# Gamma-weighted row sums moved into the edge stage of a graph layer with layer norms

## The diff under test

VectorE forms the gamma-weighted row sums of x (`xg`) piece by piece and those of the messages as one more column of `sums`, which then has 50 columns. Each centred piece of x is written to DRAM (`plain`), then gets beta added in SBUF. In the tile stage the plain x comes back from DRAM by tile for GpSimd's add; the row sum of the product is formed from the columns, PE has no beta pass, and the rows are divided anew: gamma 8 rows on GpSimd and 9 on VectorE (before 11 and 6), output 12 rows on ScalarE and 5 on VectorE (before 14 and 3). The gather ring has 10 places in place of 12.

```diff
-TG = 12
+TG = 10
-S = H + 1
+S = H + 2
-OC = 14
+OC = 12
-GA = 11
+GA = 8
...
+            def keep(p):
+                lo, hi = p * CJ, (p + 1) * CJ if p < PIECES - 1 else XJ
+                sp.wait_ge(s_xd, p + 1)
...
+                sp.dma_start(plain_v[:, lo:hi, :], xc[:, lo:hi, :]).then_inc(s_xw[p % RING], 16)
...
+            def source(k, f):
+                if f >= QRING:
+                    sp.wait_ge(s_y, k - (QRING - 1))
+                sp.dma_start(x_q[f % QRING], plain_v[:, bass.ds(k * CJ, CJ), :]).then_inc(s_xq[f % QRING], 16)
...
-                    nc.gpsimd.tensor_tensor(y_t[q], y_t[q], xc[:, bass.ds(k * CJ, CJ), :], ALU.add).then_inc(s_y, 1)
+                    pool.wait_ge(s_xq[(f - 1) % QRING], nth(k, f - 1, QRING, 16))
+                    nc.gpsimd.tensor_tensor(y_t[q], y_t[q], x_q[(f - 1) % QRING], ALU.add).then_inc(s_y, 1)
...
+            def project(lo, n, m, part, done=None):
+                if part == 0:
+                    dve.wait_ge(s_xd, n + 1)
+                    dve.wait_ge(s_mv, done)
...
+                    V.tensor_tensor(p_gx, xc[:, bass.ds(lo, XP), :], p_gc.broadcast_to([P, XP, H]), ALU.mult).then_inc(s_gx, 1)
+                elif part == 1:
+                    dve.wait_ge(s_gx, 2 * m + 1)
+                    V.reduce_sum(xg[:, bass.ds(lo, XP), :], p_gx, axis=AX_X).then_inc(s_xg, 1)
+                elif part == 2:
+                    dve.wait_ge(s_xg, 2 * m + 1)
+                    V.tensor_tensor(p_gx[:, 0:CJ - XP, :], xc[:, bass.ds(lo + XP, CJ - XP), :],
+                                    p_gc.broadcast_to([P, CJ - XP, H]), ALU.mult).then_inc(s_gx, 1)
+                else:
+                    dve.wait_ge(s_gx, 2 * m + 2)
+                    V.reduce_sum(xg[:, bass.ds(lo + XP, CJ - XP), :], p_gx[:, 0:CJ - XP, :], axis=AX_X).then_inc(s_xg, 1)
+
+            def shift(p):
+                lo, hi = p * CJ, (p + 1) * CJ if p < PIECES - 1 else XJ
+                dve.wait_ge(s_xw[p % RING], 16 * (p // RING + 1))
+                dve.wait_ge(s_gx, 2 * (p + 1) if p < PIECES - 1 else 2 * (p + 2))
+                V.tensor_tensor(xc[:, lo:hi, :], xc[:, lo:hi, :], bet[:, :, :].broadcast_to([P, hi - lo, H]), ALU.add).then_inc(s_xb, 1)
...
+                V.tensor_tensor(p_gx[:, 0:C, :], msg[:, :, :], p_gc.broadcast_to([P, C, H]), ALU.mult).then_inc(s_gm, 1)
...
+                V.reduce_sum(rhs[:, :, H + 1:S], p_gx[:, 0:C, :], axis=AX_X).then_inc(s_mv, 1)
...
-                    V.reduce_sum(vsum[h][:, :, :], y_t[q], axis=AX_X).then_inc(s_vs, 1)
...
+                    V.tensor_tensor(p_vr[:, a * CJ:b * CJ, :], agg_all[:, (r + a) * CJ:(r + b) * CJ, H + 1:S],
+                                    p_rt[h][:, a * CJ:b * CJ, :], ALU.mult).then_inc(s_vr, b - a)
...
+                    V.tensor_tensor(p_vx[h][:, a * CJ:b * CJ, :], xg[:, bass.ds(k * CJ, (b - a) * CJ), :],
+                                    p_vr[:, a * CJ:b * CJ, :], ALU.add).then_inc(s_vx, b - a)
...
+                    V.tensor_tensor(vsum[q], p_vx[h][:, i * CJ:(i + 1) * CJ, :], rs[f % 2][:, 0:CJ, :],
+                                    ALU.mult).then_inc(s_vs, 1)
...
-                    mm(row_z(w, a, b), ones[:, :], bet_k[:, :, :].broadcast_to([BK, b - a, H]), start=True, stop=False)
-                    mm(row_z(w, a, b), identf[:, :], xc[:, bass.ds(k * CJ + a, b - a), :], start=False, stop=False)
+                    mm(row_z(w, a, b), identf[:, :], xc[:, bass.ds(k * CJ + a, b - a), :], start=True, stop=False)
```

More of the change, by code:

```diff
@@ L59 @@
 CA = 10
+XP = 9
 TRING = 4
+QRING = 2
+KEPT = 5
+SHIFT = 7
+PIECES = NCH - PEEL + 1
 NST = XJ // CJ
@@ L64 @@
 ARENA = 14744
-BK = 65
 assert NST * CJ == XJ
@@ L74 @@
 SET_PHASE = 10
-SET_VTS = 42
-SET_TOTAL = 48
+SET_VTS = 34
+SET_TOTAL = 40
 TRAIL = 9
 FIRST = 13
-OC = 14
+OC = 12
 OC_END = (8, 0)
-GA = 11
+GA = 8
 ZRING = 3
@@ L89, in gnn_resnorm @@
                 gamma, beta, out):
+    plain = nc.dram_tensor("plain", (P * XJ, H), F32, kind="Internal").ap()
     sums = nc.dram_tensor("sums", (SUM_ROWS, S), F32, kind="Internal").ap()
@@ L166, in gnn_resnorm @@
         zdiff = carve3(ZK, ZW, BF16)
-        tri = carve(C * P)
+        tri = carve(C * P, BF16)
         ident = carve(P, BF16)
@@ L171, in gnn_resnorm @@
         edge = carve(ZK)
-        types = carve(NZ)
-        nodes = carve(ZW)
+        types = carve(NZ, BF16)
+        nodes = carve(ZW, BF16)
         w1s = carve(A * H, parts=A * R_ATTR)
@@ L177, in gnn_resnorm @@
         pair = [carve(NZ, BF16, parts=NZ) for _ in range(3)]
-        edge_end = at[0]
+        xg_at = at[0]
+        xg = carve3(XJ, 1)
         at[0] = 0
@@ L185, in gnn_resnorm @@
         sq = carve3(2 * CJ, H)
+        vsum = [carve3(CJ, 1) for _ in range(TRING)]
+        x_q = [carve3(CJ, H) for _ in range(QRING)]
+        assert at[0] <= xg_at
         gam = sb("gam", [P, 1, H], F32)
@@ L193, in gnn_resnorm @@
         mean_w = sb("mean_w", [P, P], F32)
-        ones = sb("ones", [BK, P], BF16)
-        bet_k = sb("bet_k", [BK, 1, H], BF16)
         ss = sb("ss", [P, 2 * CJ, 1], F32)
@@ L198, in gnn_resnorm @@
         rs = [sb(f"rs{n}", [P, 2 * CJ, 1], F32) for n in range(2)]
-        bet_part = sb("bet_part", [P, 1, H], BF16)
-        vsum = [sb(f"vsum{n}", [P, CJ, 1], F32) for n in range(2)]
         ps = [ctx.enter_context(nc.psum_tensor(f"ps{n}", [P, 2, 512], F32)) for n in range(4)]
@@ L206, in gnn_resnorm @@
         p_agg = ps[2][:, 0, :]
-        p_xs = ps[2][:, 1, 0:CJ].rearrange("p (j k) -> p j k", k=1)
-        p_ms = ps[2][:, 1, 32:32 + C].rearrange("p (j k) -> p j k", k=1)
+        p_gx = ps[2][:, 1, 0:XP * H].rearrange("p (j k) -> p j k", k=H)
+        p_xs = ps[2][:, 1, XP * H:XP * H + CJ].rearrange("p (j k) -> p j k", k=1)
+        p_ms = ps[2][:, 1, XP * H + CJ:XP * H + CJ + C].rearrange("p (j k) -> p j k", k=1)
+        p_gc = ps[2][:, 1, 512 - H:512].rearrange("p (j k) -> p j k", k=H)
+        assert XP * H + CJ + C <= 512 - H
         p_look = [ps[3][:, n, :] for n in range(2)]
@@ L212, in gnn_resnorm @@
         p_rm = ps[ZRING][:, 0, 128:128 + 2 * CJ].rearrange("p (j k) -> p j k", k=1)
+        p_vr = ps[ZRING][:, 1, 64:64 + 2 * CJ].rearrange("p (j k) -> p j k", k=1)
+        p_vx = [ps[ZRING][:, 1, 128 + 64 * n:128 + 64 * n + 2 * CJ].rearrange("p (j k) -> p j k", k=1) for n in range(2)]
         p_rt = [ps[ZRING][:, n, 0:2 * CJ].rearrange("p (j k) -> p j k", k=1) for n in range(2)]
@@ L261, in gnn_resnorm @@
         s_xd = sem("s_xd")
+        s_xw = [sem(f"s_xw{r}") for r in range(RING)]
+        s_xb = sem("s_xb")
+        s_xq = [sem(f"s_xq{r}") for r in range(QRING)]
+        s_gx = sem("s_gx")
+        s_xg = sem("s_xg")
+        s_gm = sem("s_gm")
+        s_mv = sem("s_mv")
         s_agg = [sem(f"s_agg{q}") for q in range(TRING)]
         s_out = [sem(f"s_out{q}") for q in range(TRING)]
-        s_rm, s_rt, s_t, s_y, s_q1, s_q2, s_ss, s_sd, s_rs, s_u, s_v, s_vs, s_pv, s_z, s_o, s_op = (
+        s_rm, s_rt, s_t, s_y, s_q1, s_q2, s_ss, s_sd, s_rs, s_u, s_v, s_vs, s_z, s_o, s_op = (
             sem(n) for n in ("s_rm", "s_rt", "s_t", "s_y", "s_q1", "s_q2", "s_ss", "s_sd", "s_rs", "s_u", "s_v", "s_vs",
-                             "s_pv", "s_z", "s_o", "s_op"))
+                             "s_z", "s_o", "s_op"))
         s_gam, s_vd = sem("s_gam"), sem("s_vd")
+        s_vr, s_vx = sem("s_vr"), sem("s_vx")
         block = ctx.enter_context(nc.Block())
@@ L293, in turns @@
                 body(n, n, lambda lag, n=n: n >= lag)
-            with eng.Fori(0, (NST - TPEEL) // UNROLL) as i:
+            with eng.Fori(0, (NST - TPEEL) // UNROLL - 1) as i:
                 for k in range(UNROLL):
                     body(i * UNROLL + (TPEEL + k), TPEEL + k, lambda lag: True)
-            for n in range(NST, NST + LAST):
+            for n in range(NST - UNROLL, NST + LAST):
                 body(n, n, lambda lag, n=n: n - lag < NST)
@@ L330, in _ @@
                 sp.dma_start(sums_p[:, n * CLEAR_J * S:(n + 1) * CLEAR_J * S], clear).then_inc(s_zero, 16)
+            plain_v = plain.rearrange("(p j) c -> p j c", p=P)
+            def keep(p):
+                lo, hi = p * CJ, (p + 1) * CJ if p < PIECES - 1 else XJ
+                sp.wait_ge(s_xd, p + 1)
+                if p >= RING:
+                    sp.wait_ge(s_xw[p % RING], 16 * (p // RING))
+                sp.dma_start(plain_v[:, lo:hi, :], xc[:, lo:hi, :]).then_inc(s_xw[p % RING], 16)
             for k in range(NCH - PEEL):
@@ L341, in _ @@
                 sp.dma_start(xc[:, lo:lo + CJ, :], x_v[:, lo:lo + CJ, :]).then_inc(s_xp[k % RING], 16)
+                if k >= KEPT:
+                    keep(k - KEPT)
             load(NCH - 1)
@@ L346, in _ @@
             sp.dma_start(xc[0:REST, NJ, :], x[NJ * P:N, :]).then_inc(s_x, 16)
+            for p in range(NCH - PEEL - KEPT, PIECES):
+                keep(p)
             sums_v = sums[0:NJ * P, :].rearrange("(p j) c -> p j c", p=P)
             out_v = out[0:NJ * P, :].rearrange("(p j) c -> p j c", p=P)
```

(139 more changed lines are left out.)

## The program it belongs to

```python
gate = silu(edge_attr @ W1.T + b1) @ W2.T + b2
gate = gate + adapt_logit                     # from the types of both ends
cw = where(distances < 6, 0.5 * (cos(pi * distances / 6) + 1), 0)
mj = node_mult[dst]
msg = gate * h[dst] * (cw * mj)[:, None]
agg = segment_sum(msg, src, N)
tot = segment_sum(mj, src, N)
agg = agg / clip(tot, 1e-8)[:, None]
x1 = h + agg
ref = (x1 - mean(x1)) / sqrt(var(x1) + eps) * gamma + beta
out = _layernorm(h + ref)
```

## Where the time went without the edit

| | us |
|---|---|
| median of 3 runs (lowest, highest) | 878.81 (878.17, 879.05) |
| profiled execution: time, span | 880.43, 878.6 |
| PE busy | 644.8 (73%) |
| VectorE (DVE) busy | 611.6 (70%) |
| ScalarE (ACT) busy | 484.4 (55%) |
| GpSimd (POOL) busy | 721.3 (82%) |

### Its profile

One profiled execution on the slowest core, in us unless ns is written; L12 is line 12 of the kernel. 1 busy time (PEld: TensorE's weight loads), 2 busy tenths in 40 slices (PEclk: granted clock), 3 DMA queues, 4 the chain that ended last, 5 costly groups with the idle time before them and its releaser, 6 DMA issues. The chain is left out here.

```text
span 878.6 us, 13548 instructions
## 1 busy us (share of the span) xinstructions
PE 644.8 (73%) x3490; PEld 504.7 (57%) x3490; DVE 611.6 (70%) x2092; ACT 484.4 (55%) x1404; POOL 721.3 (82%) x544
## 2 busy tenths in 40 slices
PE   0557766778777777668678577578319999999996
PEld 0447656767667667567567577568205544454453
DVE  5574866667766666667656456456248999999995
ACT  0545544544554445445544344333117999999997
POOL 7778888888888888888888877876659999999993
PEclk9986776666667666886755566565559999999999
DMA  7996544444444444444444343432253555554532
GB/s 246 417 405 173 107 86 67 80 76 86 86 87 85 87 73 75 75 86 86 87 85 86 52 86 50 60 60 14 11 158 120 189 183 183 175 186 169 183 114 114
DMA packets 76096, 106.47 MB, mean 121 GB/s; under 512 B 36978, under 2 KB 55938, under 8 KB 74242
## 3 DMA queue, kind: packets, MB, share of 16 engines
q1 hardware_dynamic: 40416, 94.75, 32.1%
q0 software_dynamic: 34496, 9.96, 15.5%
q10 hardware_dynamic: 1122, 1.04, 0.4%
HBM read 61.92 MB, written 43.79 MB: 120 GB/s over the span
## 5 line engine op out<-in xcount | busy, mean ns | idle before, releaser
L442 POOL DMA_INDIRECT sums<-arena x196 | 311.2, 1588 | 71.0 <-issue 57.9
L428 POOL DMA_INDIRECT arena<-in_table,arena x196 | 192.8, 984 | 59.7 <-issue 50.6
L912 PE MATMUL ps<-arena 128*128 128x196 bf16 x784 | 131.2, 358 | 98.5 <-ACT arena L500 98.2
L925 PEld LDWEIGHTS ps<-arena 128*128 128x128 f32 x980 | 171.5, 265 | 11.5 <-DVE arena L754 2.6
L912 PEld LDWEIGHTS ps<-arena 128*128 128x128 bf16 x784 | 109.0, 144 | 112.9 <-ACT arena L500 105.1
L925 PE MATMUL ps<-arena 128*128 128x49 f32 x980 | 164.7, 341 | 2.5 <-DVE arena L754 2.5
L500 ACT ACTIVATE arena<-arena 128x512 bf16<-128x512 int32 x196 | 129.7, 711 | 26.7 <-DMA arena<-in_attr 14.4
L565 ACT ACTIVATE arena<-ps,rs 128x48 f32<-128x48 f32 x624 | 125.1, 370 | 0.2 <-DVE arena L846 0.2
L507 ACT ACTIVATE arena<-ps,arena 128x512 bf16<-128x512 f32 x49 | 33.6, 686 | 146.7 <-PE ps L870 146.7
L700 DVE SCALAR_TENSOR_TENSOR arena<-arena 128x128 f32<-128x128 int32 x196 | 99.7, 546 | 0.0
L683 DVE SCALAR_TENSOR_TENSOR ps<-arena,ps 128x196 f32<-128x196 f32 x196 | 74.6, 422 | 35.2 <-PE ps L912 35.2
(11 more groups left out here) (105 smaller groups left out, 1087.5 us busy)
## 6 DMA issues: line engine op xcount, KB each, us to landing
sums<-xc SPq DMA_DIRECT2D x14, 1372.0 KB, 23.2
out<-arena SPq DMA_DIRECT2D x45, 408.0 KB, 2.4
xc<-in_x SPq DMA_DIRECT2D x44, 408.0 KB, 4.4
arena<-in_src_row SPq DMA_DIRECT2D x49, 256.0 KB, 3.3
arena<-sums SPq DMA_DIRECT2D x45, 220.5 KB, 2.7
arena<-sums SPq DMA_DIRECT2D x45, 196.0 KB, 2.6
arena<-in_attr SPq DMA_DIRECT2D x49, 80.0 KB, 3.9
arena<-in_table,arena POOLq DMA_INDIRECT x196, 4.2
```

The lines of the kernel that those rows point to most:

```text
L428: pool.indirect_dma_start(tg[r][:, t, :], None, table, bass.IndirectOffsetOnAxis(ap=cols[:, g:g + 1], axis=0)).then_inc(s_tg[r], 16)
L442: pool.indirect_dma_start(sums, bass.IndirectOffsetOnAxis(ap=idx[r][:, t:t + 1], axis=0), agg[q][:, t, :], None, compute_op=ALU.add).then_ ...
L912: last = mm(p_look[g][:, b * ZW:(b + 1) * ZW], above[f % 2][:, k, t * P:(t + 1) * P], zdiff[:, k, :], start=(k == 0), stop=(k == ZK - 1))
L925: last = mm(p_agg[:, k * S:(k + 1) * S], mk[:, o:o + P], rhs[:, t, :], start=(t == k), stop=(t == C - 1))
```

## On the chip

Slower: a run takes 0.83% more time than it did.

The changed kernel takes 885.42 us (median of 4 runs, 882.99 to 889.83) against 878.49 us (4 runs, 877.35 to 879.05): a ratio of 1.0083, 95% interval 1.0051 to 1.0115. It is 0.8% slower; 867 us were forecast. The profiled execution took 882.99 us with a span of 881.2 us, 2.6 us more than that of the kernel before.

A forecast was written before the change was run, and what follows sets the result against it. GpSimd's issue was taken to bound the edge stage, and four engines over 96% busy the tile stage. From 878.49 us, 14 us gained and 3 us lost gave 867 us, 8 in 10 between 855 and 884.

The forecast's parts named there:

- about 3 us lost in the edge stage: Edge stage: the allowance for all losses there, 3 us.
- 14 us gained in the tile stage: Tile stage: about 0.3 us less for each of 46 steady tiles, 14 us in all.
- GpSimd's issue rate would hold: Edge stage: GpSimd keeps its 12.2 us a chunk, because VectorE begins some chunks ahead of the scatters.
- The sum: Edge stage: scatters, gathers and the gaps before them, 268.7 + 54.6 + 135.3 + 42.0 = 500.6 us, 12.2 us for each of 41 chunks.
- VectorE's work: Edge stage: five added passes of about 4 us a chunk bring VectorE from about 8 to about 12 of 12.2 us.
- The other side: Slower kernel, chance 0.18: the edge stage loses 0.6 us or more for 44 chunks, 26 us against 14 gained, about 891 us.
- VectorE's load: Edge stage, first way to a slower kernel: VectorE becomes the pace, at 0.6 us a chunk or more; slower 0.18 in all.
- the stores' landing: Edge stage, second way to a slower kernel: stores delay the scatters' landing, 0.6 us a chunk or more; slower 0.18 in all.
- The last piece's extra work: End of the edge stage: about 8 us, said to fit into VectorE's 22.1 us wait for the first sums.
- 0.3 us less for each of 46 tiles: Tile stage: GpSimd saves 0.36 us and VectorE 0.3 us a tile of about 4.6 us, making 14 us.
- relief of every engine: Tile stage: all four engines are over 96% busy, so only relief of all of them counts, about 0.3 us a tile.
- the ring of two source buffers: Tile stage: should bear the rise of DMA from 55% towards 80%.

The follow-up runs named there:

- 1.6 us a chunk of gamma products: Kernel with beta in PSUM, with the centred gamma moved from PSUM into SBUF, giving its products two SBUF inputs: 877.83 us, 0.9989 of the kernel before.

## Looking back

### Why the prediction was wrong

**The main cause.** The forecast was 867 us, from about 3 us lost in the edge stage and 14 us gained in the tile stage; measured were 885.42 us against 878.49 us. The beta add in the edge stage (1.0 us on VectorE for each piece) read two operands from SBUF, and a scatter or gather that GpSimd issued while it ran took longer. GpSimd's issue is the pace of that stage. Its 196 scatters and 196 gathers took 11.6 us more in sum, with no more idle time before them, and its last scatter started 11.1 us later. With the beta row in PSUM and nothing else changed the last scatter started 10.5 us earlier again, and the kernel took 873.6 us, 0.9925 of the kernel before where the changed kernel stood at 1.0083. The operand's place is worth 10.5 us of the edge stage and about 1.6% by these ratios, and it turns the change from a loss into a gain.

The hold shows in single instructions. A scatter takes about 1.55 us. Eighteen that began at least 0.3 us before the end of a beta add took 1.76 to 2.29 us, and each ended 1.41 to 1.43 us after the beta add. With beta in PSUM twenty began inside the same pass and took 1.54 or 1.55 us. The mean gather rose from 980 to 1020 ns, but only to 1010 ns without the beta add's hold: the rest came with another pass of two SBUF inputs, the comparison that makes the mask, which the kernel before has too. The fuller VectorE ran it beside 33 gathers where it had been beside 3 (100 to 600 us). That this pass lengthened them is read from the traces; no run moved it.

The Trainium skill has this contention on its page "SBUF — State Buffer", section "Who interferes with whom": a VectorE instruction with two SBUF inputs contends with a GpSimd instruction that reads SBUF, and which one was issued first decides who waits. The trace agrees in one direction: a scatter begun 0.49 us into a beta add took 1.93 us, one begun 0.07 us ahead of a beta add took 1.55 us. In the other it shows no wait: 36 of the 39 beta adds from 100 to 600 us began while a scatter or gather ran, and each took 0.99 to 1.01 us. The page infers that such a pass would not hold up the making of descriptors; the indirect DMAs here were held up.

**The step that failed: GpSimd's issue rate would hold.** The sum took 500.6 us of issue in 500 us as a constant, asked only whether VectorE's work fits beside it, and allowed 3 us of loss where 11.1 us came. VectorE's work did fit, as forecast: from 100 to 200 us it is busy 97.0%, and with beta in PSUM 97.85%. (A chunk of 12.2 us was reckoned; 169 scatters in 500 us, four a chunk, make it 11.8 us.) The rate failed although VectorE was hardly ever the pace, through an operand's place that the prediction did not look at.

**The other side, as named, was the wrong mechanism.** It gave VectorE's load or the stores' landing as the ways to a slower kernel. With the stores left out, and as many bytes loaded from the input x instead, the kernel took 888.98 us and the scatters 1619 ns, so the stores were no part of it; and before its scatters GpSimd waited less for landing ones between 100 and 600 us, 0.9 us where it had been 4.0 us. VectorE's load was no part of it for the scatters either: with beta in PSUM they took 1574 ns beside a VectorE that was busy 97.85% from 100 to 200 us.

**The end of the edge stage.** The last piece's extra work was to fit into VectorE's wait of 22.1 us for the first sums. It did: the wait fell to 11.3 us and did not vanish. Against the kernel before, the one with beta in PSUM starts its last scatter 0.6 us and its tile stage 1.5 us later, so 3 us were allowance enough for all the rest of the change.

**The tile stage: right in sign, a third less than forecast.** 14 us were forecast, from 0.3 us less for each of 46 tiles; 9.3 us came. GpSimd's gamma product fell by 312 ns, where 360 were reckoned, and GpSimd reaches that pace in no more than every second tile: over the last 40 steps from tile to tile the mean fell from 4.70 to 4.49 us, 0.21 us. Its adds of x, timeline of the kernel after, from 820 to 830 us:

```profile
820.18 1.92 POOL L509 TENSOR_TENSOR arena<-arena 128x816 f32<-128x816 f32 x1
...
823.17 1.56 POOL L518 TENSOR_TENSOR arena<-arena,rs 128x816 f32<-128x816 f32 x1
824.68 1.91 POOL L509 TENSOR_TENSOR arena<-arena 128x816 f32<-128x816 f32 x1
826.55 1.00 POOL L513 TENSOR_TENSOR arena<-arena,gam 128x384 f32<-128x384 f32 x1
827.51 1.56 POOL L518 TENSOR_TENSOR arena<-arena,rs 128x816 f32<-128x816 f32 x1
829.02 1.92 POOL L509 TENSOR_TENSOR arena<-arena 128x816 f32<-128x816 f32 x1
```

A tile takes 4.50 us from 820.18 and 4.34 us from 824.68; before, nearly all took 4.65 us. The waits of the two engines from 682 to 856 us (us in total, times, longest):

```profile
DVE arena L931 <- PE ps L1111: 7.6, 19, 0.5
...
POOL arena L518 <- DVE rs L950: 2.7, 10, 0.3
```

In 19 turns VectorE waits for PE to be done with a buffer, and its reciprocal then reaches GpSimd late. Before, VectorE had no such wait in that stretch. So, as these rows read, relief of every engine did not add up to the same relief of the tile; part became a new wait. No run took that wait away. The filling of the pipeline gained nothing: the first five tiles took 23.9 us, 23.5 before.

**The loads of x by tile** were to be borne by the ring of two source buffers, and they were: with GpSimd adding x from SBUF and no loads the tile stage took 222.9 us against 224.6 us.

### What to carry to other kernels

Where GpSimd's indirect DMAs set the pace, look at each VectorE pass beside them for a second SBUF operand; with a small broadcast row put into PSUM the pass took as long here (993 ns, and 1000 ns with the row in SBUF) and left GpSimd alone. An engine whose rows show no wait but "issue" can still be slowed by a neighbour: compare the mean time of its instructions in both traces before looking for waits. Single long instructions can be a sign already in the kernel before: 43 of its scatters (100 to 600 us) began inside the comparison that makes the mask, and they took up to 1.83 us where most take about 1.55 us. And where all engines are near full, count the gain of the slowest chain over two turns, not the busy time taken off each.

### What was not expected of the hardware

- A GpSimd scatter of 1.55 us that began inside a 1.0 us pass of VectorE with two SBUF inputs was held up by the rest of that pass: it took 1.93 us when it began 0.49 us into it, 2.29 us at 0.12 us, and ended 1.41 to 1.43 us after the pass in 18 cases of 18. With one input in PSUM scatters begun inside the same pass took 1.54 or 1.55 us, although VectorE was busy 97.85%.
- VectorE did not pay for it: the beta add took 1000 ns with both inputs in SBUF and 993 ns with one in PSUM, also when a scatter or gather was already running.
- Moving 19 MB of stores in or out of the edge stage, at 55% and 45% DMA share in the stretch from 100 to 200 us, did not change the length of GpSimd's scatters (1618 and 1619 ns).
- The same length of two-input passes does not cost the same: 1.0 us a chunk of beta adds made the last scatter 10.5 us later, 1.6 us a chunk of gamma products 5.0 us. 20 scatters began inside the one and 18 inside a piece's products, which are shorter.
